# Three mixing groups moved within TensorE's order in a four-part graph network

### What is the reference?

```python
h = relu(layernorm(x)); x = x + gcn(h)        # 2 layers: A_norm @ h, two products; A_norm = dinv * A * dinv
h = relu(layernorm(x)); x = x + attention(h)  # 4 blocks: sparse attention of 4 heads, then an MLP
h = relu(layernorm(x)); x = x + diffusion(h)  # h @ W, then 3 steps of adj @ cur
h = relu(layernorm(x)); x = x + rgcn(h)       # 2 layers, 2 relations
# a relation's weights are mixed from 30 bases of 512x512:
w = jnp.einsum('rb,bio->rio', att, basis)
deg = jnp.sum(A, axis=1)
dinv = jnp.where(deg > 0, deg ** (-0.5), 0.0)
```

### What does the change do?

`mix_groups(2)` stands ahead of the wait for the diagonals rather than behind `z1`. In block 0, `mix_in_block(1)` stands behind the turned probabilities of head 0, and the call at the first output tile takes one group rather than two. The sequence of groups and their number are as before, and so are the lists of the other engines.

```diff
@@ -2008,6 +2008,7 @@
             last.then_inc(tile_ready, 1)
             for m in range(2, KT):
                 first_lows(m)
+            mix_groups(2)
             pe.wait_ge(deg_step, 2 + NT)
             out = begin(n0, B, "dinv")
             for j in range(NT):
@@ -2015,7 +2016,6 @@
             last.then_inc(tile_ready, 1)
             pe.wait_ge(emb_act, 1)
             te.matmul(begin(n0, B, "z1")[0:COND, :], fw1[:], rnd[:], start=True, stop=True).then_inc(tile_ready, 1)
-            mix_groups(2)
             s = slot(1)
             pe.wait_ge(weight_lo, 2)
             pe.wait_ge(sel_step, 8)
@@ -2212,6 +2212,8 @@
                     if i and h == 1:
                         mix_in_block(2)
                     probs_T(h - 1)
+                    if i == 0 and h == 1:
+                        mix_in_block(1)
                     scores(h)
                     mean_value(h - 1)
                     if h + 1 < HEADS:
@@ -2224,7 +2226,7 @@
                     outs[t] = begin(T, b, ("o", t))
                     part(outs[t], head(t, 0) + head(t, 1), first=True)
                     if t == 0:
-                        mix_in_block(2)
+                        mix_in_block(2 if i else 1)
                 probs_T(HEADS - 1)
                 mean_value(HEADS - 1)
                 done(("PV", HEADS - 2))
```

### Where does the old version spend its time?

The page is one execution under the profiler, slowest core; times in us unless marked ns, Lnnn a source line. Parts: engine busy times, 40 slices in busy tenths (PEclk is TensorE's granted clock), DMA queues, the critical chain, the costliest instruction groups (busy, mean ns, idle before and its releaser), DMA issues.

```text
span 839.4 us, 13163 instructions
## 1 busy us (share of the span) xinstructions
PE 811.3 (97%) x4174; PEld 618.9 (74%) x4175; DVE 555.1 (66%) x1223; ACT 397.6 (47%) x646; POOL 279.4 (33%) x296
## 2 busy tenths in 40 slices
PE   5999989999899999999999999999999999999998
PEld 3665646677578778778687787887777967688786
DVE  7999998787878677477656665683767666720210
ACT  5999985345455523366323465134562344530300
POOL 5000015434442235702366222556112725542200
PEclk9999999999999999999999999999999999999999
DMA  7899956727416544763473736547435786020100
GB/s 190 171 238 231 280 144 168 179 81 196 134 51 140 167 102 135 176 156 114 94 201 101 178 80 190 117 141 167 104 124 154 187 223 175 26 101 0 51 13 38
DMA packets 60655, 115.78 MB, mean 138 GB/s; under 512 B 4520, under 2 KB 5104, under 8 KB 60596
## 3 DMA queue, kind: packets, MB, share of 16 engines
q1 hardware_dynamic: 43412, 81.33, 40.2%
q10 hardware_dynamic: 17184, 33.69, 12.2%
HBM read 107.67 MB, written 7.34 MB: 137 GB/s over the span
## 4 chain that ended last, share of the span: by engine, by line
PE 67%; DVE 5%; ACT 1%; issue 1%; DVEq 0%
PE ring L2098 26%; PE ring L1788 19%; PE ring L2405 5%; PE ring L1806 5%; PE mix_ps L1817 4%; PE ring L2392 3%; PE ring L2333 1%; PE ring L2334 1%; DVE stats L1207 1%; PE ring L2287 1%; PE ring L2288 1%; PE ring L2292 1%; DVE xl L1585 1%; PE ring L2364 1%; DVE yp L1523 1%
## 5 line engine op out<-in xcount | busy, mean ns | idle before, releaser
L703 POOL TENSOR_TENSOR wl<-wraw,wh 128x512 fp32r<-128x512 f32 x140 | 181.1, 1324 | 265.2 <-ACT wh L809 253.7
L712 POOL TENSOR_TENSOR rstd<-ve,half 128x1 f32<-128x1 f32 x48 | 26.9, 561 | 209.0 <-DVE ve L1212 208.7
L1890 PE MATMUL ring<-ohs,ohd 128*128 128x512 f32 x312 | 80.0, 407 | 4.3 <-DVE ohs L1385 4.2
L1890 PEld LDWEIGHTS ring<-ohs,ohd 128*128 128x128 f32 x312 | 58.3, 193 | 30.1 <-issue 17.1
L1363 DVE SCALAR_TENSOR_TENSOR ohd<-iota,dstT,vals 128x256 fp32r x156 | 69.0, 477 | 3.4 <-issue 2.4
L809 ACT ACTIVATE wh<-wraw 128x2048 fp32r<-128x2048 f32 x35 | 66.8, 1909 | 5.2 <-PE ring L1788 4.9
L834 ACT ACTIVATE yT_h<-ring 128x512 fp32r<-128x512 f32 x32 | 18.4, 598 | 97.9 <-PE ring L1806 97.9
L858 ACT ACTIVATE ohs<-iota,minus_srcT 128x512 fp32r<-128x512 f32 x78 | 52.7, 714 | 8.7 <-issue 6.4
L1194 DVE TENSOR_TENSOR PT_l<-ring,PT_h 128x512 fp32r<-128x512 f32 x64 | 39.6, 681 | 16.0 <-ACT PT_h L834 16.0
L1817 PE MATMUL mix_ps<-quad,att_shift 120*32 120x512 f32 x384 | 46.8, 599 | 0.0
L834 ACT ACTIVATE qk_h<-ring,bias_columns 128x512 fp32r<-128x512 f32 x32 | 22.1, 690 | 51.8 <-PE ring L1788 43.7
(11 more groups left out here) (390 smaller groups left out, 2146.5 us busy)
## 6 DMA issues: line engine op xcount, KB each, us to landing
quad<-in_L_gnn_basis SPq DMA_DIRECT2D x60, 960.0 KB, 10.6
wraw<-in_L_gnn_m_w ACTq DMA_DIRECT2D x8, 1024.0 KB, 6.5
mix_scratch<-mixed SPq DMA_DIRECT2D x128, 32.0 KB
wraw<-in_L_gnn_wv ACTq DMA_DIRECT2D x4, 1024.0 KB, 8.1
wraw<-in_L_gnn_wq ACTq DMA_DIRECT2D x4, 1024.0 KB, 5.5
wraw<-in_L_gnn_wk ACTq DMA_DIRECT2D x4, 1024.0 KB, 5.3
wraw<-in_L_gnn_wo ACTq DMA_DIRECT2D x4, 1024.0 KB, 6.7
wraw<-mix_scratch ACTq DMA_DIRECT2D x4, 1024.0 KB, 5.7
```

The source lines that it names most:

```text
L703: last = g.tensor_tensor(wl[s][:, k, :], wraw[s][:, k, :], wh[s][:, k, :].bitcast(F32), ALU.subtract)
L1890: last = te.matmul(ring[:, banks[b], :], ohd[:, s, b, :], ohs[:, s, :], start=False, stop=False)
```

### What were the times without the change?

| what | value |
| --- | --- |
| measured time, median of 3 (lowest to highest) | 842.68 us (841.76 to 845.55) |
| profiled execution's own time, its span | 841.44 us, 839.4 us |
| TensorE matmul busy | 811.3 us (97%) |
| VectorE busy | 555.1 us (66%) |
| ScalarE busy | 397.6 us (47%) |
| GpSimd busy | 279.4 us (33%) |
| mixing matmuls, L1817, 384 records | 46.8 us |
| granted TensorE clock, all 40 slices | 9 (90% or more) |

### Faster or slower?

About level: a run takes 0.31% less time than it did.

| | before | after |
| --- | --- | --- |
| measured time, median of 20 runs each | 842.97 us | 840.57 us |
| lowest to highest | 841.47 to 845.71 us | 839.01 to 843.65 us |
| profiled execution's own time, span | 841.44 us, 839.4 us | 841.52 us, 839.5 us |

The ratio is 0.9969 with a 95% interval from 0.9961 to 0.9978: 2.6 us faster (842.97 x 0.0031), by the interval 1.9 to 3.3 us. The two profiled executions do not show it in their spans, since they differ ahead of the changed lines. So the traces are compared from an instruction just ahead of the change, the turned degrees at L2007.

A forecast was written before the change was run, and what follows sets the result against it. The prediction took TensorE, busy for 97% of the span, to bound the kernel, so only filled idle time pays: 1.5 + 0.9 = 2.4 us, and 842.7 - 2.4 is 840.3 us, with a range from 838.3 to 842.7.

The forecast's parts named there:

- 1.5 us at the inverse degrees: Inverse degrees: the pair of groups placed ahead fills TensorE's 1.52 us wait for VectorE's diagonals; gain 1.5 us.
- the later spread would cost nothing: Inverse degrees: spread 0.3 us later delays VectorE's scaling equally, but the product needing it starts only at 163.
- The second term: Block 0: one group, about 0.93 us, fits the 1.28 us wait ahead of head 1's scores; gain 0.9 us.
- a wait of at most a few tenths: Block 0's output rows: the shorter pair opens at most a few tenths of a us.
- the scaled probabilities (ready at 285.8): Block 0's output rows: next work needs head 3's probabilities, scaled by 285.8, while the pair ends at 286.9.
- the clock as level: Whole kernel: TensorE's granted clock stands at its upper level in every slice of the profile.

The follow-up runs named there:

- The first move alone: Against the kernel before, only the two mixing groups moved ahead of the spread of the inverse degrees, block 0 unchanged: median 840.8 us, ratio 0.9965.

### Why was the prediction right in its total and wrong in one step?

The forecast was 840.3 us, 2.4 us less than before, from 1.5 us at the inverse degrees and 0.9 us in block 0. Measured were 840.57 us and 2.6 us less (ratio 0.9969, 0.9961 to 0.9978). The total agrees, but its parts do not: the second was forecast too high, and about as much came from something that the forecast does not have. That they cancel is luck.

**The main cause: the two groups fill the wait at the inverse degrees.** TensorE had stood idle for 1.52 us until VectorE's diagonals came. With the pair ahead, the stretch from the turned degrees to the first matmul of the second weights fell from 7.87 to 6.28 us. With this move alone the kernel took 840.8 us against 843.1 us (ratio 0.9965), as much as with both moves. The move of the block's group alone left 0.9996. The same pair put right behind the spread of the inverse degrees left the wait at 1.52 us and gained nothing (1.0019). So the pair pays where it fills the wait, and using it earlier behind the wait does not. This term had been forecast at 1.5 us and measured 1.6 us in the trace. That the later spread would cost nothing also held: the product with the scaled matrix follows without a wait (at 163.10 us after and 162.99 us before, so 1.54 us earlier counted from the turned degrees).

**The second term was mis-sized: 0.9 us forecast, 0.3 us found.** In block 0 one group was moved from the output rows, where two stood, into the wait ahead of head 1's scores. The step that failed is the claim that the output rows would open a wait of at most a few tenths by that, which the forecast then counted as nothing in its 0.9 us; the wait that opened is 0.49 us. The wait ahead of head 1's scores did fall, from 1.28 to 0.28 us. But those scores wait for VectorE, and in the trace they start 3.24 us behind head 0's turned probabilities with and without the group. A filled wait moves nothing by itself: the gain can only come where the group is taken away. There the pair of 1.92 us had covered VectorE's emptying of the bank that the second output tile writes. With one group left, TensorE reached that tile early and waited 0.49 us, and from the group to the tile it took 1.56 us, not 0.93. Head 0's to head 3's turned probabilities fell from 39.15 to 38.81 us. The prediction had looked at the scaled probabilities (ready at 285.8) and missed the emptying behind them, which ended at 286.4, 0.4 us ahead of the pair's end. With VectorE's two pieces of work in the other order that wait vanished, which shows that the emptying was its cause. One of equal length (0.49 us) came one step later, for the scaled probabilities, and block 0 gained nothing (38.90 against 38.80 us). So VectorE's work sets the pace there in either order.

**What stood in for the missing 0.6 us may be the clock; this is not shown.** The prediction read the clock as level, from one execution. In an execution of the kernel with the block's move alone, the granted clock fell to 0.50 within 2 us of the end of the 1.52 us wait, and the same stretch took 9.51 us in place of 7.87, 1.64 us more. Of the runs beside one another on one chip, 14 of 35 of the kernel before and 5 of 12 with the block's move alone had a mean granted clock of 0.998 or less; on a second chip it was 4 of 23 before and 3 of 12 with the pair behind the spread. All these kernels have the wait open. In the runs with the pair ahead of the wait, it was 2 of 56. The mean of all 35 runs before is 843.55 us, and that of the 21 at a clock above 0.998 is 842.50 us. The first move alone, with no run at a low clock, averages 840.85 us. By this count 1.65 us of its gain is there at equal clock, as much as the filled wait, and 1.05 us goes with the low clock. The Trainium skill, "TensorE: Matmul & The Clock Gate", section "What's actually happening", says that the array's clock has two levels, 1.2 and 2.4 GHz, chosen by how busy TensorE has recently been. The one trace with falls agrees on the levels: its windows show 1.00 outside the falls and 0.50 inside, with values between only where a window holds both.

Two things weaken the count. The mean clock does not say where a fall was: the traced execution has two, one behind this wait and one behind a 2.03 us wait for a basis load 95 us earlier. And the runs at a low clock have more against them than the falls. The 12 runs before at 0.998, which is one fall, average 844.78 us, 2.3 us above those at a higher clock, though the one fall measured cost 1.64 us. An estimate with 1.64 us for each of the 16 falls that the mean clocks stand for (12 runs at 0.998, two at 0.996) gives 0.75 us on the average of 35 runs.

**What stays open.** Spare matmuls in the same wait, which save no time themselves, left no run of 12 at a clock of 0.998 or less, but the kernel took 842.86 us, ratio 1.0009, not the 0.9988 that the clock's share would give. That kernel and the one with the pair behind the spread lie 0.94 and 0.75 us above the kernel before at equal clock, and no trace shows why: from the turned degrees on, both have 699.1 us, against 699.0 us before. Ahead of them, TensorE's waits on basis loads come to between nothing and 3.3 us in the eight profiles, which is more than the whole effect. So the clock's share rests on the clock records and one trace, and the one test of it by time went against it.

### What carries over to other kernels?

Work that fills a wait gains only where it is taken from a place that does not need it: look there at every release that the old work covered, also those that showed no wait. One execution's profile can hide what happens in others (here 14 of 35 runs had a low mean clock, and the profiled one did not); the mean granted clock of each run, set beside its time, shows that it happens, but not where. And before a part of a gain is put down to the clock, it pays to fill the same wait with spare work and look at the time: here it did not follow.

### What did the runs show of the hardware?

- In one traced execution the granted clock of TensorE fell to 0.50 behind an idle time of 1.52 us, and behind another of 2.03 us. In others it did not fall behind waits of the same lengths: 1.52 us in the kernel before and with the pair behind the spread, 2.03 us with both moves and the bank emptied first. The fall behind the 1.52 us wait cost 1.64 us.
- The order in which VectorE works also sets what runs beside it: four scalings of a 128x512 tile took 1.68 us, and 2.71 us when they came 1.21 us later. The whole difference is in the last one, which took 1.51 us in place of 0.48 and started behind the start of GpSimd's splitting of a weight. That the two share something is inferred from the overlap, and was not tested by itself.
- The Trainium skill, "TensorE: Matmul & The Clock Gate", section "Architectural detail: the array is 16× 32×32, not 1× 128×128", says that VectorE works its instructions strictly in order. With the emptying ahead of the scaling the trace agrees: VectorE stood idle for 1.72 us until ScalarE's `oT_h` was there at 284.83, though ScalarE had ended head 3's last exponential by 284.22, and the scaling started only at 285.70, behind the emptying.
